# TensorE's order in the attention units: ring piece, scores, transposed scores, values

## The chip, the core and the metric

The kernel runs on one NeuronCore of a Trainium2 chip. The metric is the device time of one launch in microseconds (us), as the median of several runs. The result has to agree with a reference in fp32.

## The reference

One transformer block on 16 sequences of 256 tokens of width 256: cross attention with 16 heads of width 16 on a context of 256 tokens, then a feed-forward part with 8 experts (the 2 best of 8 for each token) and one shared expert.

```python
x = x + xattn(layernorm(x), ctx, ctx, mask, Wq, bq, Wk, bk, Wv, bv, Wo, bo)
x = x + ffn(layernorm(x), gate_w, experts_gate_up, experts_down, shared...)

def xattn(Q, K, V, mask, ...):
    q, k, v = Q @ Wq + bq, K @ Wk + bk, V @ Wv + bv      # 16 heads of 16
    scores = einsum('bhqd,bhkd->bhqk', q, k) / sqrt(16)
    scores = where(mask == 0, -1e9, scores)
    return einsum('bhqk,bhkd->bhqd', softmax(scores), v) @ Wo + bo

def ffn(x, ...):
    s = softmax(x @ gate_w.T); w = s * top2(s)
    out = sum over experts of w[e] * (silu(x @ G[e].T) * (x @ U[e].T)) @ D[e].T
    return out + sigmoid(x @ shared_gate.T) * shared_expert(x)
```

## The kernel before

The attention part takes the first 445 us or so, the feed-forward part the rest. The change touches the attention part alone.

All engines run the same two nested loops: iterations `i`, one for each sequence (batch) b plus a few at the end, and in each iteration eight units `u`. g = 8 i + u numbers the units. What runs in a unit is worked out ahead by the functions `units` and `uses` and by the tables `slots` and `lag`. In a steady unit TensorE does up to four things, in this order:

- **Scores S** (`scores`, L1129): unit n of batch b makes a tile of 128 query rows for 4 heads in a PSUM pair `ps_st`: 4 mask matmuls (L1126, 64x64 quarters, 512 columns), then 8 matmuls of q and k (L1145, 48x64, 256 columns). VectorE takes the row maximum of it (`tensor_reduce` into `mx`, L1019). S lags the unit number by 8 (`LAG_S`).
- **The ring piece**: one short job whose output goes to one of the two PSUM tiles `ps_m` (the "ring"; `wait_bank` waits until the piece two before has been read). By unit of the iteration: u=0 transposes of the maxima (mt, L1306) and the router with the ranks (rt, L1443, L1389 to L1393), u=1 and u=2 transposes of x and of the context (xt, ct, L1187), u=3 and u=4 the projections q and k (L1200, L1206; 14 matmuls of 128x256), u=5 the projection v (L1331, L1336; 14 such), u=6 transposes of the rows (ht, L1434), u=7 the output projection o (L1272, L1276; 14 such). ScalarE and VectorE read its output in the same unit of their own programs.
- **Transposed scores T** (`scores_t`, L1149): 4 mask matmuls and 8 matmuls of k and q (L1161) into the other PSUM pair. ScalarE takes the exponential of it (`p`, L822). T lags by 20 (`LAG_T`).
- **Values V** (`values`, L1165): every second unit (u = 0, 2, 4, 6), 16 fp32 matmuls (L1177) of the exponentials with v. V lags by 21 (`LAG_V`).

In the steady part every S uses the same pair and every T the other (`pair`). `wait_pair` lets S(n) start only when the maximum of S(n-1) has been taken, and T(n) only when the exponential of T(n-1) is done. VectorE's program in a unit is: the maximum of this unit's S (L1019), then normalisation or statistics if any, then its part of the ring piece (xt, ct L1069; q, k L1075; o L1035 to L1047; rt L1379 to L1400), then the parts of the routing (slots L1406 to L1409 in u=1, route L1359 to L1373 in u=5) and the row halves (L1093 in u=2, L1099 in u=4). ScalarE reads the ring piece first (L791, L797, L783) and then does the exponential. From iteration 7 on, GpSimd sends the rows of one batch to the experts' regions by four indirect DMAs (L1418), behind the slots of u=1.

S and T run together in the units g = 20 to 135, 116 units in 14.5 iterations. Before g = 20 only S runs, after 135 only T. From L1351 pieces of the shared expert fill the units behind g = 135.

Of the kernel before, what the change touches and what calls it, by code (L numbers as in the profile page):

```python
# [165 lines left out]
def attention(nc, sb, sem, xr, fwh, fwl, ident, moe, x, ctx, mask, w_in, bias_in, w_o, ffn_in, gate_in, ident_in,  # L166
# [4 lines left out]
    with ExitStack() as here:  # L171
# [99 lines left out]
        s_sub = sem("s_sub")  # L271
# [47 lines left out]
        def wait_bank(eng, k):  # L319

            if use[k] // 2:
                eng.wait_ge(s_free[use[k] % 2], use[k] // 2)
# [13 lines left out]
        for i in range(ITER):  # L336
            for u in range(8):
                s, st, _ = units(i, u)
# [535 lines left out]
        def _(eng):  # L874
# [117 lines left out]
            for i in range(ITER):  # L992
                for u in range(8):
# [18 lines left out]
                    s, _, _ = units(i, u)  # L1012
# [18 lines left out]
                    for kind, b in uses(i, u):  # L1031
                        if kind == "o":
                            eng.wait_ge(s_o, b + 1)
                            tiles = xr[:, TT * b:TT * b + TT, :]
                            eng.tensor_tensor(tiles, bank((kind, b))[:, :].rearrange("p (t d) -> p t d", t=TT), tiles,  # L1035
                                              ALU.add).then_inc(s_res, 1)
                            eng.wait_ge(s_res, b + 1)
                            eng.nop().then_inc(free((kind, b)), 1)
                            for tt in range(TT):
                                last = eng.bn_stats(f6[:, tt, :], xr[:, TT * b + tt, :])  # L1040
                            link(last)
                            if b >= 2:
                                eng.wait_ge(s_pow2, b - 1)
                            for tt in range(TT):
                                last = eng.bn_aggr(fmv[b % 2][:, tt, :], f6[:, tt, :])
                            link(last)
                            eng.nop().then_inc(s_st2, 1)  # L1047
                        elif kind == "rt":
                            eng.wait_ge(s_rt, b + 1)
                            logits(eng, link, moe, bank((kind, b)), s_sub)  # L1050
                            if b == 1:
                                eng.wait_ge(s_small, 64)
                            if b:
                                places(eng, link, moe, bank((kind, b)))
                            eng.nop().then_inc(free((kind, b)), 1)
                            if b and i >= NB:
                                slots_of(eng, link, moe, b - 1)
                        elif kind == "rk":
                            eng.wait_ge(s_rt, b + 1)
                            places(eng, link, moe, bank((kind, b)))  # L1060
                            eng.nop().then_inc(free((kind, b)), 1)
                            slots_of(eng, link, moe, b - 1)
                            eng.wait_ge(moe.f_c, 16)
                            eng.tensor_tensor(moe.after, moe.base, moe.lane.broadcast_to([P, NE]), ALU.add)\
                                .then_inc(moe.f_after, 1)
                        elif kind in ("xt", "ct"):
                            s_in, (hi, lo), s_out, s_used = (s_xh, xT, s_xl, s_q) if kind == "xt" else (s_ch, cT, s_cl, s_v)
                            eng.wait_ge(s_in, b + 1)
                            eng.tensor_tensor(lo[:, :], bank((kind, b))[:, :], hi[:, :], ALU.subtract).then_inc(s_out, 1)  # L1069
                            eng.wait_ge(s_out, b + 1)  # L1070
                            eng.nop().then_inc(free((kind, b)), 1)
                        elif kind in ("q", "k"):
                            s_in, hl, s_out = (s_qh, qhl, s_ql) if kind == "q" else (s_kh, khl, s_kl)
                            eng.wait_ge(s_in, b + 1)
                            eng.tensor_tensor(hl[:, :, 1, :], bank((kind, b))[:, :].rearrange("p (h t) -> p h t", h=2),  # L1075
                                              hl[:, :, 0, :], ALU.subtract).then_inc(s_out, 1)
                            eng.wait_ge(s_out, b + 1)
                            eng.nop().then_inc(free((kind, b)), 1)
# [39 lines left out]
        def _(eng):  # L1118
# [139 lines left out]
            for i in range(ITER):  # L1258
                for u in range(8):
                    s, st, pv = units(i, u)  # L1260
                    first = 8 * i + u > LAST_T + 1
                    if first:
                        shared_piece(i, u)
                    if s:
                        scores(*s)
                    for kind, b in uses(i, u):
                        if kind == "o":
# [71 lines left out]
                    if (i, u) == (0, 2):  # L1339
                        wait_bank(eng, "mask")  # L1340
                        eng.wait_ge(s_mbf, 1)
                        for kt in range(TT):
                            for qt in range(TT):
                                at = kt * SEQ + qt * P
                                last = eng.transpose(bank("mask")[:, at:at + P], nz[:, qt, kt * P:(kt + 1) * P], ident[:, :])
                        last.then_inc(s_mbT, 1)
                    if st:
                        scores_t(*st)
                    if pv and pv[1] % 2 == 1:
# [667 lines left out]
```

## Time and profile before

| | us |
|---|---|
| median of 3 runs | 831.08 |
| the runs | 829.6, 831.08, 833.85 |
| the profiled execution | 836.35 |
| its span in the trace | 834.3 |
| TensorE busy | 756.3 (91%) |
| VectorE busy | 542.1 (65%) |
| ScalarE busy | 394.2 (47%) |
| GpSimd busy | 338.8 (41%) |

The span is cut in 40 slices by the page; the shares of busy time below are in tenths of a slice. A slice is 21 us, a little less than one iteration of the attention loop.

```
PE   4789899999999999987989889999999999978987
DVE  6666688888888888976556777433333333456777
PEclk9879999999999999999998999999999999988999
```

In the attention part (slices 1 to 19) TensorE and VectorE are both nearly full. In the expert part TensorE alone is.

### The profile page before, as it was taken

The page shows a single profiled execution, that of the slowest core. Times are in us where ns is not written, and L with a number is a line of the kernel's source. Part 1 is how long each engine was busy: PE and PEld are TensorE (multiplying, and loading weights), DVE is VectorE, ACT ScalarE, POOL GpSimd, SP SyncE. Part 2 cuts the span into 40 slices and gives each one's busy share as a digit, 9 for nine tenths or more (in the row PEclk, how much of TensorE's full clock was granted, in tenths as well). Part 3 has the DMA queues.
Part 4 walks back from the last instruction along what each step waited for, and adds up shares of the span by engine and source line. Part 5 has one row for each costly group of instructions (what it writes and reads, how often), then busy time and mean ns, then how long its engine had stood idle before and what let it go on. Part 6 is the DMA issues. An engine that isn't in the chain of part 4 may idle for free.

```text
span 834.3 us, 21927 instructions
## 1 busy us (share of the span) xinstructions
PE 756.3 (91%) x8123; PEld 465.6 (56%) x8123; DVE 542.1 (65%) x1174; ACT 394.2 (47%) x679; POOL 338.8 (41%) x504
## 2 busy tenths in 40 slices
PE   4789899999999999987989889999999999978987
PEld 3445555555555555543446446677777777634554
DVE  6666688888888888976556777433333333456777
ACT  4125556556556555654634543444444444312232
POOL 6232233544556455455466250121212122475661
PEclk9879999999999999998999999999999999988999
DMA  5654555544454445446342233889989888542742
GB/s 173 176 153 124 177 159 156 176 139 120 142 162 147 143 131 151 132 142 171 103 131 58 77 108 80 157 169 170 163 167 168 171 159 156 139 126 77 223 123 71
DMA packets 164234, 118.26 MB, mean 142 GB/s; under 512 B 108450, under 2 KB 143522, under 8 KB 164132
## 3 DMA queue, kind: packets, MB, share of 16 engines
q1 hardware_dynamic: 145844, 79.65, 40.1%
q0 software_dynamic: 10272, 28.88, 11.4%
q10 hardware_dynamic: 8016, 8.33, 3.1%
q8 instruction: 69, 1.13, 0.6%
q14 instruction: 33, 0.27, 0.1%
HBM read 52.78 MB, written 38.14 MB: 109 GB/s over the span
## 4 chain that ended last, share of the span: by engine, by line
PE 56%; DVE 23%; issue 7%; another core or an unknown queue 5%; DMA 4%; ACT 3%; SPq 2%; DVEq 0%; ACTq 0%
PE ps_st L1915 15%; PE ps_st L1486 12%; DVE mx L1019 9%; PE ps_m L1930 8%; PE ps_st L1126 4%; PE ps_m L1497 3%; PE ps_o L1497 2%; PE ps_o L1177 2%; PE ps_st L1145 2%; PE ps_m L1200 2%; DVE arena L1075 1%; DMA qk_scratch<-arena 1%; PE ps_st L1497 1%; PE ps_st L1161 1%
## 5 line engine op out<-in xcount | busy, mean ns | idle before, releaser
L1019 DVE TENSOR_REDUCE mx<-ps_st 128x4 f32<-128x1024 f32 x128 | 155.5, 1216 | 44.9 <-PE ps_st L1145 26.7
L822 ACT ACTIVATE p<-ps_st 128x1024 f32<-128x1024 f32 x128 | 131.0, 1024 | 90.2 <-PE ps_st L1161 79.8
L1915 PE MATMUL ps_st<-fwh,p 128*128 x568 | 137.9, 313 | 1.4 <-DMA p<-expert_rows 1.4
L1687 POOL DMA_DIRECT2D sorted_out<-p x71 | 38.4, 541 | 181.6 <-ACT p L1744 178.0
L1418 POOL DMA_INDIRECT expert_rows<-hrow,slot x64 | 65.2, 1018 | 75.9 <-DVE slot L1409 55.8
L1915 PE MATMUL ps_st<-fwl,p 128*128 x284 | 88.8, 313 | 0.0
L1126 PE MATMUL ps_st<-maskq,identb 64*64 64x512 bf16 x512 | 53.6, 409 | 25.1 <-DVE mx L1019 16.8
L1486 PE MATMUL ps_st<-q,arena 128*128 128x512 f16 x264 | 68.1, 412 | 6.5 <-issue 6.2
L1915 PEld LDWEIGHTS ps_st<-fwh,p 128*128 128x128 f16 x568 | 55.6, 98 | 28.5 <-issue 2.0
L1486 PE MATMUL ps_st<-qk,arena 128*128 128x512 f16 x264 | 61.9, 387 | 3.5 <-DVE qk L938 1.6
L1695 POOL DMA_INDIRECT p<-sorted_out,xn x52 | 52.9, 1016 | 28.0 <-issue 14.9
L1126 PE MATMUL ps_st<-mb_k,identb 64*64 64x512 bf16 x256 | 52.7, 408 | 12.0 <-ACT p L822 8.5
L1744 ACT ACTIVATE p<-ps_m 128x256 f32<-128x256 f32 x71 | 27.2, 383 | 70.4 <-PE ps_m L1930 67.9
L1836 DVE TENSOR_TENSOR qk<-ps_st,maskq 128x352 f32<-128x352 f32 x36 | 18.9, 524 | 60.6 <-PE ps_st L1915 60.5
L1836 DVE TENSOR_TENSOR qk<-ps_st,vx 128x352 f32<-128x352 f32 x35 | 18.4, 525 | 59.9 <-PE ps_st L1915 59.9
L1200 PE MATMUL ps_m<-arena 128*128 128x256 f16 x256 | 54.0, 283 | 0.8 <-ACTq L745 0.4
L1126 PE MATMUL ps_st<-turned_k,identb 64*64 64x512 bf16 x256 | 52.7, 409 | 0.0
L1486 PEld LDWEIGHTS ps_st<-q,arena 128*128 128x128 f16 x264 | 26.8, 104 | 44.2 <-issue 20.7
L1126 PEld LDWEIGHTS ps_st<-maskq,identb 64*64 64x64 bf16 x512 | 14.7, 104 | 62.6 <-DVE mx L1019 40.3
L1177 PE MATMUL ps_o<-p,vx 128*17 128x256 f32 x704 | 48.6, 396 | 0.0
L1486 PEld LDWEIGHTS ps_st<-qk,arena 128*128 128x128 f16 x264 | 25.1, 99 | 36.2 <-issue 7.9
L797 ACT ACTIVATE arena<-ps_m 128x512 f16<-128x512 f32 x32 | 19.0, 595 | 54.9 <-PE ps_m L1206 32.8
(240 smaller groups left out, 1786.5 us busy)
## 6 DMA issues: line engine op xcount, KB each, us to landing
sorted_out<-p POOLq DMA_DIRECT2D x71, 128.0 KB, 2.9
qk_scratch<-arena SPq DMA_DIRECT2D x32, 256.0 KB, 2.6
arena<-ffn_dram SPq DMA_DIRECT2D x15, 544.0 KB
qk<-qk_scratch SPq DMA_DIRECT2D x44, 128.0 KB, 2.9
arena<-ctx_dram SPq DMA_DIRECT2D x16, 256.0 KB
hT_dram<-hT ACTq DMA_DIRECT2D x16, 256.0 KB
out_dram<-xr SPq DMA_DIRECT2D x16, 256.0 KB
xr<-x_dram SPq DMA_DIRECT2D x7, 512.0 KB, 4.2
```

The source lines that it names most:

```text
L822: eng.activation(expo[n % 4][:, :, :], ps_st[pair["T", n]][:, :].rearrange("p (h q) -> p h q", h=4), ACT.Exp, scale=SCALE).then_inc(s_e, 1)
L1019: eng.tensor_reduce(mx[b % 2][:, qt, :].rearrange("p (h g j) -> p h g j", h=2, g=HG)[:, :, hg, :], ps_st[pair["S", 8 * b + n]][:, :].rearr ...
L1126: mm(ps[to, 2 * hh * SEQ:2 * (hh + 1) * SEQ], identb[rows, rows], bias[rows, :].unsqueeze(1).broadcast_to([64, 2, SEQ]), start=True, stop= ...
L1177: last = mm(ps_o[32 * j:32 * j + DK + 1, hg * SEQ:(hg + 1) * SEQ], vx[b % 3][:, kt, 4 * hg + j, :], expo[(8 * b + 2 * hg + kt) % 4][:, 2 * ...
L1200: mm(oo, w[:, at:at + P], srcT[xl][:, dc * SEQ:(dc + 1) * SEQ], start=dc == 0 and (wl, xl) == TERMS[0], stop=False)
L1418: eng.indirect_dma_start(expert_rows, bass.IndirectOffsetOnAxis(moe.slot[:, j, n:n + 1], 0), hrow[:, tt, :], None).then_inc(moe.s_sc[b % 3 ...
L1486: last = eng.matmul(o[:, :], moe.sw[:, wl, at:at + P], moe.hT[blk % 2][:, :, xl, dc, :], start=dc == 0 and (wl, xl) == (0, 0), stop=dc == ...
L1497: last = eng.matmul(o, (hh, hl)[xl][:, c, j * P:(j + 1) * P], moe.sw[:, wl, at:at + D], start=c == 0 and (wl, xl) == (0, 0), stop=c == NC ...
L1687: eng.dma_start(sorted_out[k * P:(k + 1) * P, :], ys[k % 3][:, :]).then_inc(r_st[k % 3], 16)
L1695: eng.indirect_dma_start(ya[n % NGB][:, j, :], None, sorted_out, bass.IndirectOffsetOnAxis(packed[:, j, n:n + 1], 0)).then_inc(r_ga[n % NG ...
L1915: last = mm(o[:, 0:INTER], xgT[k % NXG][:, xl, dc, :], (fwh, fwl)[wl][:, bass.ds(e, 1), w0 + dc * INTER:w0 + (dc + 1) * INTER], start=dc = ...
L1930: last = mm(ps_d[2 + b % 2][:, 0:D], turned(b)[:, xl, c, :], (fwh, fwl)[wl][:, bass.ds(e, 1), at:at + D], start=c == 0 and (wl, xl) == (0, ...
```

## The change

In units in which both S and T run, TensorE does S after the ring piece, directly ahead of T. In units with S alone (g = 8 to 19) the order stays. The second hunk adds a wait on VectorE: for batch 0 alone, the PSUM tile of the router is only given free after the subtraction that reads it (`s_sub`) has ended.

```diff
@@ vector: kind == "rt" @@
                             if b:
                                 places(eng, link, moe, bank((kind, b)))
+                            else:
+                                eng.wait_ge(s_sub, 1)
                             eng.nop().then_inc(free((kind, b)), 1)
@@ tensor @@
                     if first:
                         shared_piece(i, u)
-                    if s:
+                    if s and not st:
                         scores(*s)
                     for kind, b in uses(i, u):
...
                         last.then_inc(s_mbT, 1)
+                    if s and st:
+                        scores(*s)
                     if st:
                         scores_t(*st)
                     if pv and pv[1] % 2 == 1:
```

## Rows read from the trace of the kernel before

**Rows 1.** The page, part 1: busy us (share of span) and instructions of two engines.

```profile
PE 756.3 (91%) x8123; PEld 465.6 (56%) x8123; DVE 542.1 (65%) x1174; ACT 394.2 (47%) x679; POOL 338.8 (41%) x504
```

**Rows 2.** Windows view, two iterations: length, each engine's busy us (count), clock, DMA.

```profile
106.20:128.40 22.20, 21.40 (x333) 12.42 (x331) 18.15 (x29) 14.43 (x20) 9.19 (x17) 1.00 0.57 166
...
298.20:322.30 24.10, 22.37 (x359) 12.92 (x347) 20.53 (x48) 14.38 (x22) 12.77 (x21) 1.00 0.46 143
```

**Rows 3.** Waits view, whole span: who waited for whom, us, times, longest.

```profile
DVE mx L1019 <- PE ps_st L1145: 26.7, 26, 2.2
...
PE ps_st L1126 <- DVE mx L1019: 17.6, 27, 2.6
```

**Rows 4.** Timeline, TensorE, 111 to 125 us: start, length, line, tiles, shapes, count.

```profile
111.28 0.66 PE L1187 MATMUL ps_m<-ident,xn 128*128 128x128 f32 x4
111.86 0.40 PE L1126 MATMUL ps_st<-mb_k,identb 64*64 64x512 bf16 x2
...
112.67 0.41 PE L1126 MATMUL ps_st<-maskq,identb 64*64 64x512 bf16 x4 [0.18 <-DVE mx L1019]
...
113.82 0.40 PE L1126 MATMUL ps_st<-mb_k,identb 64*64 64x512 bf16 x2
...
114.38 1.06 PE L1177 MATMUL ps_o<-p,kv 128*17 128x256 f32 x16
115.37 0.41 PE L1126 MATMUL ps_st<-maskq,identb 64*64 64x512 bf16 x4
...
117.56 0.40 PE L1126 MATMUL ps_st<-mb_k,identb 64*64 64x512 bf16 x2
...
118.03 0.39 PE L1126 MATMUL ps_st<-maskq,identb 64*64 64x512 bf16 x4
...
124.18 0.39 PE L1161 MATMUL ps_st<-qk 49*64 49x256 f16 x8
124.40 0.39 PE L1126 MATMUL ps_st<-maskq,identb 64*64 64x512 bf16 x4
124.62 0.39 PE L1145 MATMUL ps_st<-qk 48*64 48x256 f16 x8
124.94 0.62 PE L1434 MATMUL ps_m<-identh,hrow 128*128 128x128 f16 x8
125.70 0.40 PE L1126 MATMUL ps_st<-mb_k,identb 64*64 64x512 bf16 x2
```

**Rows 5.** Timeline, VectorE, the maxima of units 0, 1, 3, 4, 6, 7, 0.

```profile
109.43 1.22 DVE L1019 TENSOR_REDUCE mx<-ps_st 128x4 f32<-128x1024 f32 x1 [0.22 <-DVE fmv L1045]
111.39 1.22 DVE L1019 TENSOR_REDUCE mx<-ps_st 128x4 f32<-128x1024 f32 x1 [0.74 <-PE ps_st L1145]
...
116.13 1.22 DVE L1019 TENSOR_REDUCE mx<-ps_st 128x4 f32<-128x1024 f32 x1
...
119.27 1.23 DVE L1019 TENSOR_REDUCE mx<-ps_st 128x4 f32<-128x1024 f32 x1
...
125.06 1.22 DVE L1019 TENSOR_REDUCE mx<-ps_st 128x4 f32<-128x1024 f32 x1 [1.38 <-PE ps_st L1145]
...
128.29 1.16 DVE L1019 TENSOR_REDUCE mx<-ps_st 128x4 f32<-128x1024 f32 x1
...
131.64 1.22 DVE L1019 TENSOR_REDUCE mx<-ps_st 128x4 f32<-128x1024 f32 x1 [0.22 <-PE ps_m L1306]
```

**Rows 6.** Timeline, 303 to 313 us: GpSimd, TensorE, VectorE, ScalarE around the scatter.

```profile
303.68 1.09 POOL L1418 DMA_INDIRECT expert_rows<-hrow,slot  x1 [4.49 <-DVE slot L1409]
...
304.47 0.39 PE L1145 MATMUL ps_st<-qk 48*64 48x256 f16 x8
...
306.43 1.23 DVE L1019 TENSOR_REDUCE mx<-ps_st 128x4 f32<-128x1024 f32 x1 [0.85 <-remote]
...
308.70 0.60 ACT L797 ACTIVATE arena<-ps_m 128x512 f16<-128x512 f32 x1 [4.31 <-remote]
...
310.69 0.40 PE L1126 MATMUL ps_st<-mb_k,identb 64*64 64x512 bf16 x2 [0.45 <-ACT p L822]
...
313.10 1.22 DVE L1019 TENSOR_REDUCE mx<-ps_st 128x4 f32<-128x1024 f32 x1
```

## The prediction

> **What bounds the kernel now.** I read the page's busy times first, then the windows of single iterations, the waits, and the timeline of TensorE and VectorE side by side for one iteration. TensorE is busy 91% of the span [rows 1]. That alone doesn't make it the bound of the attention part. One iteration early on, ahead of GpSimd's scatters, takes 22.2 us with 21.40 us of TensorE and 18.15 of VectorE; one later takes 24.1 us with 22.37 and 20.53 [rows 2]. Both engines are nearly full, and each waits for the other: VectorE 26.7 us in total for scores, TensorE 17.6 us in total for the maximum [rows 3]. This is the sign of a ring of work through both. The ring is this: S of a unit can start when the maximum of the last S has been taken, and the maximum can start when S is done. From the start of a maximum to the start of the next S are 1.28 us (111.39 to 112.67) [rows 4, 5], and from the start of S to the start of its maximum 0.66 (124.40 to 125.06) [rows 4, 5]. A unit has on average 22.2 / 8 = 2.8 us, so the bare ring of 1.94 us has 0.8 us to spare. The rest of the unit is the other work of VectorE behind the maximum, or the other work of TensorE between two S. Whichever is longer in that unit sets its length. The bound therefore changes from unit to unit, and it is the placement of work that counts, not the sum of it.
>
> **Part 1: the changes of tile form.** S and T both work in 64x64 quarters, the ring pieces in 128x128 form, and V in 128x17 form. Without a change of form the last eight matmuls of T are followed after 0.22 us by the masks of S (124.18 to 124.40); with a change, the same eight matmuls of S are followed after 0.32 us by ht (124.62 to 124.94) [rows 4]. A change costs 0.10 us of TensorE. Before, two units hold S, ring, T, V, S, ring, T, with T and the next S directly behind each other: six changes. After, they hold ring, S, T, V, ring, S, T: five. So 58 changes go in 116 units, 58 x 0.10 = 5.8 us, if all of it lay on the path. That from V to a ring piece is in no row; V to S takes 0.99 us from start to start (114.38 to 115.37) [rows 4]. I take 0.99 for V and a ring piece too, since it is the nearest row, and keep 0.89 (no change paid) as the low end.
>
> A drain at each change is what the Trainium skill states ("TensorEngine Tiling (Array Packing)", section Key Properties: changing the tiling mode, not only the tile, drains TensorE). By that rule the reordering could only help, by the 5.8 us above, and the time would be 825.3. Whether it helps is left to the ring below.
>
> **Part 2: what lies between two S.** The lengths, start to start [rows 4]: S directly ahead of T 0.47 (as T ahead of S, 117.56 to 118.03); T ahead of V or a ring piece 0.56 (113.82 to 114.38); V 0.99; transposes of x or the context 0.58 (111.28 to 111.86); ht 0.76 (124.94 to 125.70). From S at 115.37 to T at 117.56 are 2.19, of which S is 0.56, so the projection q is 1.63; k, v and o have as many matmuls of the same shape, and I take 1.63 for them. Before, the ring piece of unit u lies between S(u) and S(u+1); after, that of unit u+1 does. V runs in even units. So before, V shares its interval with the light pieces mt/rt, ct and ht, and once with k. After, it shares it with those of the odd units: xt, q, v, o, three of them heavy. From S to S:
> - units 2 to 3: before 0.56 + 0.58 + 0.56 + 0.99 = 2.69 (measured 115.37 - 112.67 = 2.70 [rows 4]); after 0.47 + 0.56 + 0.99 + 1.63 = 3.65
> - units 3 to 4: before 0.56 + 1.63 + 0.47 = 2.66; after 0.47 + 0.56 + 1.63 = 2.66
> - units 4 to 5: before 0.56 + 1.63 + 0.56 + 0.99 = 3.74; after 3.65
> - units 5 to 6: before 2.66; after, with ht, 0.47 + 0.56 + 0.76 = 1.79
> - units 6 to 7: before 0.56 + 0.76 + 0.56 + 0.99 = 2.87; after, with o, 3.65
>
> The sum over the iteration falls by the four changes, but the long intervals now stand where VectorE has little other work, and the short ones are lifted to 1.94 by the bare ring.
>
> **Part 3: one early iteration walked through.** Time 0 is the maximum of unit 0. S1 starts when that maximum is done, at 1.28, and its maximum at 1.28 + 0.66 = 1.94. S2 starts at 1.94 + 1.28 = 3.22. S3 = 3.22 + 3.65 = 6.87, on TensorE; its maximum at 7.53. S4 = 6.87 + 2.66 = 9.53. The maximum of unit 4 is held by VectorE, 3.14 us behind that of unit 3 (116.13 to 119.27) [rows 5]: 10.67, and the next S would be free at 11.95. S5 = 9.53 + 3.65 = 13.18, later than that, so TensorE sets it; maximum at 13.84. S6 = 13.84 + 1.28 = 15.12 (TensorE would be ready at 13.18 + 1.79 = 14.97). S7 = 15.12 + 3.65 = 18.77, maximum at 19.43. From there to the next unit 0 VectorE needs 3.35 us (128.29 to 131.64) [rows 5], within which mt, rt and S0 fit: 22.78. The iteration before took 131.64 - 109.43 = 22.21 [rows 5]. The change costs 0.57 us in an early iteration, take 0.6. With V at 0.89 the three heavy intervals give 0.3 back and leave 0.3. There are 4.5 iterations of this kind ahead of the first scatter (half of batch 1, and batches 2 to 5): 2.7 us.
>
> **Part 4: the later iterations.** While GpSimd issues its four indirect DMAs (first at 303.68), what TensorE has done comes up late: the last matmuls of S3 start at 304.47 and last 0.39, and VectorE, idle, gets them only at 306.43; ScalarE gets q at 308.70; and T of unit 4 starts at 310.69, having waited for the exponential [rows 6]. That lateness is why these iterations take 24.1 us [rows 2]. How the new order meets it no row shows. Upper bound: T4 can't start before 310.69, and S5 now stands behind T4, V and v: 310.69 + 0.56 + 0.99 + 1.63 + 0.66 = 314.53 for its maximum, against 313.10 [rows 6], 1.4 us worse. Lower bound: nothing comes late any more, and the iteration takes 23.0, near the early one's sum, 1.0 better. Between them: T3 now follows S3 directly, 0.47 behind it and no longer 2.19, while S3 itself is 0.95 later by part 2, so T3 is 0.8 us earlier (0.47 + 0.95 - 2.19) and its exponential lets T4 go earlier by up to that, or by one call of GpSimd (1.1 us long [rows 6]) if the reports come in such steps. That leaves 1.4 - 1.0 = 0.4 us worse. I take it, since this half of the ring is the one that the rows show to be late. There are 10 such iterations (batches 6 to 15): 4.0 us.
>
> **The rest at nothing.** The moved S issues no DMA, and moves past no queue but TensorE's. What reads the ring pieces on ScalarE and VectorE finds them ready earlier: VectorE still does the maximum first, so the pieces of ring output are not taken sooner except where it waited for them. mt waits for the maximum of unit 7 and now stands ahead of S0, which waited for the same; the 0.6 to 0.8 us that it adds ahead of S0 lie under the 3.35 us that VectorE needs there; without that cover it would cost that much in each iteration. The new wait of VectorE on `s_sub` comes once, for batch 0, behind a subtraction on 16 columns that the engine has just issued. Behind it stand the release of a PSUM tile and the rest of that unit. I bound it by 0.1 and 0.3 us and count nothing. After the attention part all work hangs on the end of it, so what it loses is passed on.
>
> **Sum.** 2.7 + 4.0 = 6.7 us. Against the profiled execution's own 836.35 us that is 843.1; the median of the runs is 5.3 us below the profiled one, and 831.08 + 6.7 = 837.8.
>
> **Rivals.**
> - *TensorE is the bound throughout, and the saved changes of form come off* (chance 0.2). For it: TensorE is busy 21.40 of 22.2 us [rows 2]. Against it: VectorE gives it the next S to do only 1.28 us behind each maximum, and TensorE waits for that 27 times [rows 3]. It decides as soon as VectorE's idle time ahead of the maxima does not grow. Price 58 x 0.10 = 5.8 us, 825.3 us.
> - *The order is only rotated* (chance 0.27). Between two S and between two T the same kinds of work lie as before; if the later iterations get back from earlier T and earlier ring pieces what the early ones lose (0.27 us in each of 10 against 2.7), the sum is nothing: 831, and 829 to 835 with V's bounds. It would show as early iterations of 22.8 and later ones of 23.8.
> - *T4 is as late as before and drags V, v and S5 with it in every later iteration* (chance 0.13). Price 10 x 1.4 + 2.7 = 16.7 us, 847.8 us.
> - *The reordering isn't what it says*: where S and T don't run together it doesn't apply, 12 of 128 units; 116 of 128 are reordered, so this is no case of its own.
>
> **How the numbers follow.** The forecast, early iterations 0.3 to 0.8 us longer and later ones 0.1 to 0.9 longer, gives 834 to 843 and has a chance of 0.4. With the case of late T4 and the edge of rotation that is slower by over 0.5% (about 4.2 us, the least that a measurement of this kernel can tell from no change) with 0.53; within 0.5% 0.27; faster by more 0.20. The likeliest time is 837.8. The range takes in the dear case with some room and most of the cheap one: 826 to 850.
>
> **What would show it.** Right: VectorE's idle time ahead of the maxima for want of scores rises well above 26.7 us, mostly in units 3, 5 and 7; TensorE's S to S interval from unit 2 to 3 goes from 2.7 to about 3.65; TensorE's own busy time falls by some 5 us; early iterations take 22.8 us. Wrong: early iterations at or under 22.2 us, or maxima that still follow at the old distance in units 3 and 7, or later iterations near 23. The largest unknown is when TensorE's reports come up during the scatters.

## The result and the profile after

| | before | after |
|---|---|---|
| median of the runs, us | 833.70 (10 runs, 829.6 to 838.18) | 856.44 (10 runs, 849.78 to 861.64) |
| the profiled execution, us | 836.35 | 861.14 |
| its span, us | 834.3 | 859.0 |
| last exponential of the attention part ends at, us | 444.7 | 467.5 |
| start of the maxima of batch 6 and of batch 15, us | 154.3, 370.2 | 153.5, 392.5 |

The ratio is 1.0269 (95% interval 1.0232 to 1.0306): slower, by 22.7 us on the medians. In what follows the medians take in all executions, and the ratios leave out slow ones (more than 1.5% above the fastest of the same kernel), which matters in experiments 6, 13 (whose five fast ones have a median of 844.68 us) and 4 (whose profile is of a slow one). The forecast was 6.7 us, and the range ended at 850. Of the 24.7 us that the span grew, 22.8 are there when the last exponential ends. They arise between batch 6 and the start of batch 15, in the iterations that hold the scatters: those take 239.0 us instead of 215.9, 23.1 more.

The page's part 1 and the clock line of its part 2, to be set beside [rows 1]:

```profile
PE 759.0 (88%) x8123; PEld 473.7 (55%) x8123; DVE 539.7 (63%) x1174; ACT 393.5 (46%) x679; POOL 338.8 (39%) x504
...
PEclk9789999999999999998999999999999999987998
```

TensorE has the same instructions and is not less busy but 2.7 us more, in a longer span. In a program in which changes of form were saved, that already says that something else costs TensorE time. The windows view of the kernel after: one early iteration (batch 4), then batch 10 and batch 11, then the whole stretch of batches 6 to 14. Columns as in [rows 2]; the number after the engines is the granted clock.

```profile
107.60:130.20 22.60, 20.60 (x338) 12.83 (x326) 17.56 (x29) 13.95 (x20) 8.87 (x17) 1.00 0.56 173
258.70:283.70 25.00, 21.53 (x355) 13.21 (x346) 20.37 (x48) 14.31 (x22) 12.61 (x21) 1.00 0.44 137
283.70:311.00 27.30, 23.09 (x351) 13.77 (x347) 20.39 (x47) 14.31 (x22) 12.60 (x21) 0.94 0.43 125
153.50:392.50 239.00, 206.44 (x3131) 123.68 (x3126) 180.95 (x412) 129.06 (x198) 112.71 (x178) 0.94 0.45 132
```

And the stretch of batches 6 to 14 in the kernel before:

```profile
154.30:370.20 215.90, 200.12 (x3131) 116.56 (x3123) 181.81 (x413) 129.31 (x198) 113.23 (x178) 1.00 0.49 146
```

Three things are to be seen. At full clock TensorE is less busy than before in a like iteration: 20.60 against 21.40 us early, 21.53 against 22.37 late [rows 2]. So TensorE does save, some 0.8 us in each. Yet the iterations are longer: 22.6 against 22.2 and 25.0 against 24.0. And there are now iterations of a second kind, of 27.3 us at a mean clock of 0.94. The kernel before had a clock of 1.00 through the whole stretch of 215.9 us; after, it is 0.94 over 239.0.

The lengths of the eight steps, from the start of one maximum to that of the next, in us. "Late" is a typical iteration with scatter; the last line is batch 11, with a fall of the clock.

| step | 0-1 | 1-2 | 2-3 | 3-4 | 4-5 | 5-6 | 6-7 | 7-0 | sum |
|---|---|---|---|---|---|---|---|---|---|
| before, batch 4 | 1.96 | 2.04 | 2.70 | 3.14 | 3.20 | 2.59 | 3.22 | 3.36 | 22.2 |
| after, batch 4 | 1.96 | 1.97 | 3.62 | 3.15 | 3.11 | 1.96 | 3.62 | 3.22 | 22.6 |
| before, late (10) | 2.01 | 2.52 | 3.70 | 3.70 | 2.93 | 3.52 | 2.47 | 3.19 | 24.0 |
| after, late, full clock (10) | 2.49 | 2.49 | 4.42 | 3.15 | 3.37 | 3.62 | 2.36 | 3.14 | 25.0 |
| after, late, with a fall (11) | 4.05 | 2.49 | 4.43 | 3.15 | 4.11 | 3.61 | 2.36 | 3.14 | 27.3 |

The waits view, to be set beside [rows 3]: who waited for whom, us in total, times, longest.

```profile
ACT p L822 <- PE ps_st L1163: 107.7, 108, 5.7
DVE mx L1019 <- PE ps_st L1147: 78.9, 70, 2.8
```

VectorE's wait for scores rose from 26.7 to 78.9 us. In the kernel before, ten more waits ahead of the maxima stand under another name, `remote`, and belong to it as well:

```profile
DVE mx L1019 <- remote: 10.9, 10, 3.2
```

That makes 37.6 us before. It is TensorE, or what lies in TensorE's queue ahead of S, that now comes last.

### The profile page after: what moved, and what is told of

It is laid out like the page before. It is cut to its first block, busy times and chain, and to the rows that moved or that the text cites. A ratio compares the mean times of both kernels' runs of the same rounds, so it can differ in the third digit from the quotient of the medians.

```text
span 859.0 us, 21927 instructions
## 1 busy us (share of the span) xinstructions
PE 759.0 (88%) x8123; PEld 473.7 (55%) x8123; DVE 539.7 (63%) x1174; ACT 393.5 (46%) x679; POOL 338.8 (39%) x504
## 4 chain that ended last, share of the span: by engine, by line
PE 63%; DVE 19%; issue 8%; ACT 4%; another core or an unknown queue 3%; DMA 1%; SPq 1%; DVEq 0%; ACTq 0%
PE ps_st L1919 14%; PE ps_st L1490 10%; PE ps_m L1934 8%; DVE mx L1019 8%; PE ps_o L1179 6%; PE ps_st L1128 6%; PE ps_m L1202 3%; PE ps_m L1338 2%; PE ps_m L1501 2%; PE ps_st L1147 2%; PE ps_o L1501 2%; PE ps_st L1163 2%; ACT p L822 1%; PE ps_m L1189 1%
## 5 line engine op out<-in xcount | busy, mean ns | idle before, releaser
L1019 DVE TENSOR_REDUCE mx<-ps_st 128x4 f32<-128x1024 f32 x128 | 155.7, 1218 | 82.9 <-PE ps_st L1147 78.9
L1128 PE MATMUL ps_st<-maskq,identb 64*64 64x512 bf16 x512 | 55.7, 425 | 22.4 <-DVE mx L1019 21.3
L1490 PE MATMUL ps_st<-q,arena 128*128 128x512 f16 x264 | 66.3, 399 | 8.9 <-issue 7.8
L1128 PE MATMUL ps_st<-mb_k,identb 64*64 64x512 bf16 x256 | 51.5, 398 | 13.5 <-ACT p L822 11.9
L1748 ACT ACTIVATE p<-ps_m 128x256 f32<-128x256 f32 x71 | 27.2, 383 | 69.6 <-PE ps_m L1934 67.2
L1179 PE MATMUL ps_o<-p,vx 128*17 128x256 f32 x704 | 54.0, 431 | 0.0
L1490 PEld LDWEIGHTS ps_st<-qk,arena 128*128 128x128 f16 x264 | 25.4, 99 | 36.0 <-issue 7.1
L641 POOL CAST fwh<-arena 128x272 f16<-128x272 f32 x60 | 22.2, 407 | 48.7 <-DMA arena<-ffn_dram 48.7
```

The source lines that it names most:

```text
L1019: eng.tensor_reduce(mx[b % 2][:, qt, :].rearrange("p (h g j) -> p h g j", h=2, g=HG)[:, :, hg, :], ps_st[pair["S", 8 * b + n]][:, :].rearr ...
L1128: mm(ps[to, 2 * hh * SEQ:2 * (hh + 1) * SEQ], identb[rows, rows], bias[rows, :].unsqueeze(1).broadcast_to([64, 2, SEQ]), start=True, stop= ...
L1179: last = mm(ps_o[32 * j:32 * j + DK + 1, hg * SEQ:(hg + 1) * SEQ], vx[b % 3][:, kt, 4 * hg + j, :], expo[(8 * b + 2 * hg + kt) % 4][:, 2 * ...
L1490: last = eng.matmul(o[:, :], moe.sw[:, wl, at:at + P], moe.hT[blk % 2][:, :, xl, dc, :], start=dc == 0 and (wl, xl) == (0, 0), stop=dc == ...
```

## The experiments

The rows call for two accounts. The first, mine, is theory 1 in each expectation as it stood at that time, and the others there are its rivals. It says that the order itself costs the time, in two ways: V and a projection now stand together between two S, and a quiet stretch of TensorE ahead of S0 makes its clock fall. The main rival is that the late reports during GpSimd's scatters do it and that the order is harmless without them. Each run is compared with the kernel before on the same chip.

**Unit 0 of a late iteration.** TensorE in the kernel after, 307 to 315 us (timeline; columns as in [rows 4]):

```profile
307.50 0.39 PE L1163 MATMUL ps_st<-qk 49*64 49x256 f16 x8
309.20 0.38 PE L1308 MATMUL ps_m<-ident,mx 128*16 128x128 f32 x2 [1.31 <-DVE mx L1019]
309.76 0.18 PE L1447 MATMUL ps_m<-gh,hT 128*128 128x9 f16 x1 [0.18 <-DVEq L1038]
...
310.27 0.41 PE L1128 MATMUL ps_st<-maskq,identb 64*64 64x512 bf16 x4
...
311.07 0.65 PE L1163 MATMUL ps_st<-qk 49*64 49x256 f16 x8
311.65 1.91 PE L1179 MATMUL ps_o<-p,vx 128*17 128x256 f32 x16
313.49 1.00 PE L1189 MATMUL ps_m<-ident,xn 128*128 128x128 f32 x4
314.41 0.41 PE L1128 MATMUL ps_st<-maskq,identb 64*64 64x512 bf16 x4
...
315.10 0.39 PE L1163 MATMUL ps_st<-qk 49*64 49x256 f16 x8
```

T7 ends at 307.9. Then TensorE waits 1.31 us for the maximum of unit 7, does two transposes, waits for VectorE to free the ring's tile, does 17 narrow matmuls, and reaches S0 only at 310.27. In that iteration the clock falls to half of full speed (1.2 GHz instead of 2.4): the same V takes 1.91 us, which takes 1.06 at full clock, and T 0.65 instead of 0.39. The next S is late by what this costs, and step 0 to 1 takes 4.06 us. The windows view has the granted clock of that stretch:

```profile
311.00:314.00 3.00, 3.00 (x31) 1.20 (x24) 1.79 (x6) 1.02 (x1) 0.89 (x2) 0.50 0.03 8
```

Experiment 1 fills that stretch: ten matmuls whose output is overwritten go into mt's tile ahead of the wait for the maximum.

```diff
                             wait_bank(eng, (kind, b))
+                            if st and s:
+                                eng.wait_ge(s_idb, 2)
+                                for _ in range(10):
+                                    mm(bank((kind, b))[:, 0:2 * P], identh[:, :], moe.tri[:, :], start=True, stop=True)
                             eng.wait_ge(s_mx, 8 * b + 8)
```

> The changed kernel, with ten matmuls of 128x256 (about 1.1 us of TensorE) put into unit 0 ahead of the wait for the maximum of unit 7. Their output goes to the ring tile that the mt transposes then overwrite, so nothing else changes. Theory 1 (the fall of the clock is a large part of the loss, and the quiet stretch of TensorE between T of unit 7 and S of unit 0 brings it about): no stretch at half clock from 150 to 370 us, the six iterations of 26 to 27.4 us become 25.0, the step from the maximum of unit 0 to that of unit 1 is 2.4 to 2.5 us in all of them and never 4.06; median 843 to 847 us. Theory 2 (the time is lost by placement and late reports, the clock only falls along with it): the iterations stay at 26 to 27 us and the median at 856 us.

Measured: 863.96 us against 844.53, ratio 1.0219 (1.0154 to 1.0284). Step 0 to 1 is 2.49 in every late iteration and none has a fall there, as expected; the time is not. The falls went to unit 4 (at 193, 220, 299, 326 and 353 us), where step 4 to 5 became 5.7 us. Windows view, an iteration without and one with a fall, and V in unit 4:

```profile
233.30:259.20 25.90, 22.79 (x367) 14.20 (x358) 20.44 (x48) 14.31 (x22) 12.64 (x21) 1.00 0.46 132
285.10:312.30 27.20, 24.20 (x365) 14.77 (x357) 20.09 (x48) 14.40 (x22) 12.62 (x21) 0.94 0.43 125
```

```profile
298.57 1.91 PE L1179 MATMUL ps_o<-p,vx 128*17 128x256 f32 x16
```

There is thus a second quiet stretch, ahead of T4. It lies behind a late report. The filling also costs something by itself: an iteration without a fall takes 25.9 us here instead of 25.0, as step 4 to 5 is 4.1 us instead of 3.4. The total therefore doesn't tell what the falls at unit 0 were worth.

**The late reports.** The kernel after around a scatter, in four timelines. GpSimd and VectorE:

```profile
318.50 1.09 POOL L1422 DMA_INDIRECT expert_rows<-hrow,slot  x1 [6.52 <-DVE slot L1413]
...
322.49 0.96 POOL L1422 DMA_INDIRECT expert_rows<-hrow,slot  x1 [0.30 <-issue]
```

```profile
317.59 1.22 DVE L1019 TENSOR_REDUCE mx<-ps_st 128x4 f32<-128x1024 f32 x1
...
322.01 1.23 DVE L1019 TENSOR_REDUCE mx<-ps_st 128x4 f32<-128x1024 f32 x1 [1.62 <-PE ps_st L1147]
```

TensorE and ScalarE:

```profile
320.24 0.39 PE L1147 MATMUL ps_st<-qk 48*64 48x256 f16 x8
...
320.68 0.39 PE L1163 MATMUL ps_st<-qk 49*64 49x256 f16 x8
...
324.68 0.40 PE L1128 MATMUL ps_st<-mb_k,identb 64*64 64x512 bf16 x2 [0.76 <-ACT p L822]
```

```profile
323.51 1.02 ACT L822 ACTIVATE p<-ps_st 128x1024 f32<-128x1024 f32 x1 [2.81 <-remote]
```

The last matmuls of S3 start at 320.24; VectorE, idle for 1.62 us, starts on their maximum only at 322.01. Those of T3 start at 320.68; ScalarE, idle for 2.81, gets them at 323.51, and T4 waits for that exponential till 324.68. V, v and S5 stand behind T4.

Experiments 2 and 3 take the scatters' indirect DMAs out of the kernel after and of that before.

```diff
-            eng.indirect_dma_start(expert_rows, bass.IndirectOffsetOnAxis(moe.slot[:, j, n:n + 1], 0),
-                                   hrow[:, tt, :], None).then_inc(moe.s_sc[b % 3], 16)
+            at = (TOPK * n + j) * P
+            eng.dma_start(expert_rows[at:at + P, :], hrow[:, tt, :]).then_inc(moe.s_sc[b % 3], 16)
```

> The changed kernel with the four indirect DMAs of a batch replaced by four plain DMAs of GpSimd of the same 128 KB each, to fixed rows. The experts then work on other rows than they should, with the same tiles and sizes; a zero fill of the rows at the start costs DMA time there, so iterations 7 and later are to be compared, not the total. Theory 1 (indirect DMAs of GpSimd delay TensorE's reports): no report of TensorE later than 0.2 us; the step from the maximum of unit 2 to that of unit 3 falls from 4.42 to 3.6 us, iterations at full clock from 25.0 to 23.8 us. Theory 2 (the reports are late because of the DMA traffic or of the order itself): the step stays at 4.4 and the iterations at 25.0.

> The kernel before with the same replacement of the indirect DMAs by plain ones. Theory 1: the step from unit 2 to unit 3 falls from 3.65 to 2.8 us, iterations 7 to 14 from 24.0 to about 22.6 us; the difference between the two orders is then that of the early iterations and of the longer maxima chain, 1.0 to 1.3 us an iteration. Theory 2: iterations stay at 24.0 us.

Measured: 864.03 us (ratio 1.0221) after, 847.10 (1.0024, 0.9984 to 1.0064) before. The filling with zeros at the start puts off the attention part by 26 to 29 us, so these totals say nothing against the kernels with indirect DMAs; what counts is the iteration and the difference of the two, 16.9 us (experiment 2 has only two runs). No report comes late in either. Windows of two late iterations of the kernel after and of one of that before:

```profile
255.30:278.70 23.40, 21.26 (x355) 13.28 (x351) 20.42 (x47) 14.60 (x22) 10.88 (x21) 1.00 0.52 147
278.70:303.30 24.60, 21.47 (x355) 13.38 (x351) 22.19 (x47) 14.67 (x22) 11.40 (x21) 1.00 0.46 138
```

```profile
273.20:296.20 23.00, 21.79 (x355) 13.01 (x347) 21.09 (x47) 14.63 (x22) 11.40 (x21) 1.00 0.51 148
```

The whole stretch of batches 6 to 14, experiment 2 and then 3:

```profile
182.90:401.70 218.80, 195.43 (x3135) 120.96 (x3127) 190.39 (x413) 131.63 (x198) 99.54 (x178) 0.98 0.49 144
```

```profile
180.30:387.20 206.90, 197.04 (x3131) 116.85 (x3123) 185.97 (x412) 131.62 (x198) 99.65 (x178) 1.00 0.53 153
```

Two answers. The late reports belong to the indirect DMAs: plain ones of the same size don't bring them. And the rival, that the order is harmless without them, falls: without any late report the new order still costs 11.9 us in these nine iterations, against 23.1 with them, and still has falls, though only two (at 328 and 352 us). At 1.6 us a fall (the price comes from experiment 13 below) that leaves 8.7 us, about 1.0 in an iteration, as much as with late reports (25.0 against 24.0). So the late reports add little at full clock; with them there are eight falls and not two.

**The old order put back in units 7 and 0** (experiment 4):

```diff
-                    if s and not st:
+                    if s and (not st or u in (0, 7)):
                         scores(*s)
...
-                    if s and st:
+                    if s and st and u not in (0, 7):
                         scores(*s)
```

> The changed kernel, but S stays ahead of the ring piece in units 7 and 0. Theory 1 (the clock falls because mt, which waits for the maximum of unit 7, stands ahead of S0 and o no longer fills the time before T7): no fall of the clock from 150 to 370 us, step 0 to 1 back at 2.0 to 2.1 us, iterations 24.4 to 24.8 us, median 841 to 846 us. Theory 2 (the heavy pieces q, k, v ahead of S make the loss, the clock is incidental): iterations stay at 26 us or more, median above 850 us.

Measured: ratio 1.0139 (1.0038 to 1.0239). The early iteration is back at 22.06 us; the falls are again at unit 4 and not at unit 0, and an iteration with one takes 27.2.

```profile
257.40:284.60 27.20, 23.18 (x355) 13.69 (x347) 20.20 (x48) 14.52 (x22) 12.70 (x21) 0.94 0.44 126
```

So the fall in unit 0 needs mt and rt ahead of S0: with the old order there, in this run and in experiments 8 and 9 below, none comes at unit 0. The one in unit 4 doesn't need it.

**V moved to the odd units** (experiments 5 and 6), to part it from the projections:

```diff
-            for late in (LAG_S, LAG_T, LAG_V):
+            for late in (LAG_S, LAG_T, LAG_V + (g < 134)):
...
-            g = 8 * i + u - LAG_V - 7
+            g = 8 * i + u - (LAG_V + (8 * i + u < 134)) - 7
```

> The changed kernel with V (and what follows it on ScalarE) one unit later, so in odd units instead of even ones, up to unit 133; then as before. Between two S it now lies beside the light pieces xt/ct, k, ht and mt. Theory 1 (the loss at full clock is V and a heavy ring piece in one interval between two S): the step from the maximum of unit 2 to that of 3 falls from 3.62 to 3.0 us or less, an early iteration (batch 4) takes 22.3 us instead of 22.6, the step 4 to 5 falls below 3.1 early. Theory 2 (the order S directly ahead of T is what costs, wherever V is): the early iteration stays at 22.6 us or more with step 2 to 3 at 3.6. The later iterations depend on the scatter's late reports; no number is claimed beyond 24 to 26 us.

> The kernel before with V one unit later in the same way, so that there V lies beside q, v and o. Theory 1 (the companion of V between two S decides): the early iteration of batch 4 grows from 22.2 to about 22.5 us, with the steps 3 to 4, 5 to 6 and 7 to 0 longer and 4 to 5 shorter; the sign is the opposite of the run on the changed kernel. Theory 2: no change, 22.2 us.

Measured: 875.39 (ratio 1.0468, 1.0399 to 1.0538) and 866.17 (1.0331, 1.0255 to 1.0407). In the kernel after step 2 to 3 fell to 2.70 and 4 to 5 to 2.71 us as expected, but both kernels got a new wait: the normalisation is now later, and the output projection waits for GpSimd. That costs over 2 us in each iteration and hides the comparison, so these two settle nothing of the rest.

```profile
290.24 0.28 PE L1274 MATMUL ps_m<-bhl,tri 128*128 128x256 f16 x1 [2.59 <-POOL onl L675]
```

**Both quiet stretches filled** (experiment 7): the filler of experiment 1, and the projection k once more between S and T of unit 4, with the same result.

```diff
                         scores(*s)
+                        for kind, b in uses(i, u):
+                            if kind == "k":
+                                project(kind, b, WK, cT, ones[:, 0:1].broadcast_to([P, SEQ]), 1).then_inc(s_k, 1)
                     if st:
                         scores_t(*st)
```

> The changed kernel with TensorE kept busy in both quiet stretches: ten matmuls ahead of mt's wait in unit 0, and in unit 4 the projection k computed a second time between S and the T that waits for the late exponential (1.5 us, the same values into the same tile; the report of k comes after it). Theory 1 (each fall of the clock needs a quiet stretch ahead of it, and there are two, so that filling one moved the fall to the other): no stretch at half clock from 150 to 370 us, all iterations from batch 7 on at 25.0 to 25.9 us, ratio to the kernel before 1.010 to 1.018. Theory 2 (the falls come anyway): stretches at half clock remain and iterations of 27 us with them.

Measured: 859.72, ratio 1.0316 (1.0247 to 1.0386). Of falls the expectation held: there is none from 150 to 372 us, and the iterations of batches 7 to 13 all take 25.8 or 25.9. The total did not, since the second k also lengthens the early iterations, where nothing was to be won (batch 4 takes 24.36 us instead of 22.60).

```profile
289.20:315.00 25.80, 24.30 (x379) 15.36 (x375) 20.42 (x47) 14.59 (x22) 12.63 (x21) 1.00 0.46 132
```

**The new order where the ring piece is light** (experiment 8): only in units 1, 2 and 6. **Only in unit 3** (experiment 9), where q and V come together. **In all units but 5** (experiment 10). **None, only the added wait of VectorE** (experiment 11). The edits are one condition each, here of experiment 9:

```diff
-                    if s and not st:
+                    if s and (not st or u not in (3,)):
                         scores(*s)
...
-                    if s and st:
+                    if s and st and u in (3,):
                         scores(*s)
```

> The new order in units 1, 2 and 6 alone (ring pieces xt, ct, ht), the old order in the others. Theory 1 (only a heavy ring piece ahead of S delays VectorE): early iterations 21.9 to 22.2 us, later ones 23.5 to 24.3, ratio 0.99 to 1.005. Theory 2 (any S behind its ring piece costs): ratio about 3/8 of the changed kernel's, 1.01.

> The new order in unit 3 alone (V of unit 2 and the projection q ahead of S3), the old one in all other units. Theory 1 (placement): in the early iteration of batch 4 the step from unit 2 to 3 grows from 2.70 to 3.62 us and is partly taken back in the next step, iteration 22.2 to 22.6; in the later ones the step 2 to 3 is 3.6 to 4.4 us, iterations 24.0 to 24.8 without a fall of the clock; ratio 1.003 to 1.010. Theory 2 (no single unit matters, it is the whole order): ratio 1.000 with iterations of 22.2 and 24.0.

> The new order in all units but 5, so that S5 does not stand behind v after a late T4. Theory 1 (the late exponential holds T4, and T4, V and v hold S5): the step 4 to 5 of the later iterations falls from 3.37 to 4.1 us to 2.7 to 3.0, iterations without a fall of the clock from 25.0 to 24.3 us, ratio 1.014 to 1.022. Theory 2 (S5 is held by something else): step and ratio as in the changed kernel, 1.027.

> The kernel before with the second hunk alone, the wait of VectorE on the subtraction of batch 0. All theories: no difference, ratio 0.997 to 1.003; it is one wait of under 0.3 us.

Measured:

| | us | ratio, 95% | batch 4 | late, full clock | falls from 150 to 372 us |
|---|---|---|---|---|---|
| 8, units 1, 2, 6 | 835.19 | 1.0027 (0.9996 to 1.0059) | 22.07 | 24.3 | 0 |
| 9, unit 3 | 852.58 | 1.0222 (1.0148 to 1.0296) | 23.42 | 24.8 | 5 |
| 10, all but 5 | 851.13 | 1.0187 (1.0115 to 1.0259) | 23.02 | 24.6 to 25.4 | 4 |
| 11, wait only | 835.18 | 1.0010 (0.9975 to 1.0045) | 22.21 | 24.0 | 0 |

The windows of a late iteration of experiments 8 and 9:

```profile
274.20:298.50 24.30, 22.07 (x355) 12.98 (x347) 20.39 (x48) 14.31 (x22) 12.69 (x21) 1.00 0.47 139
```

```profile
286.30:312.70 26.40, 23.55 (x355) 13.66 (x347) 20.77 (x47) 14.66 (x22) 12.71 (x21) 0.94 0.42 126
```

One unit is enough: with the new order in unit 3 alone the loss is nearly the whole. The maxima of units 2 and 3 of batch 4 in that run:

```profile
114.59 1.23 DVE L1019 TENSOR_REDUCE mx<-ps_st 128x4 f32<-128x1024 f32 x1
118.84 1.22 DVE L1019 TENSOR_REDUCE mx<-ps_st 128x4 f32<-128x1024 f32 x1 [1.47 <-PE ps_st L1147]
```

The step is 4.25 us. In unit 2 the old order puts ct behind S2, in unit 3 the new one puts q ahead of S3, so S 0.56 + ct 0.58 + T 0.56 + V 0.99 + q 1.63 = 4.32 us lie between the two starts (lengths of the prediction's part 2). My expectation had left ct out of that sum. The changed kernel has no interval of this length early on (3.62), so the run shows that one unit can lose as much, not that unit 3 is the whole of the changed kernel's loss. For the same reason experiment 10, which cured unit 5 (step 4 to 5 is 2.65), hurt before S6, where v and ht now come together (in batch 4 step 5 to 6 is 2.61 instead of 1.96, and 6 to 7 3.83 instead of 3.62). The added wait costs nothing that can be measured, as the prediction had it.

**The scatter split** (experiments 12 to 16): two of the four indirect DMAs stay where they were, the other two go behind GpSimd's subtraction of the low halves of o. In experiment 16 each goes to a place of its own.

```diff
-                    scatter(eng, moe, b, hrow[b % 3], expert_rows)
+                    scatter(eng, moe, b, hrow[b % 3], expert_rows, 0)
...
                     last.then_inc(s_onl, 1)
+                if 0 <= i - 7 < NB:
+                    scatter(eng, moe, i - 7, hrow[(i - 7) % 3], expert_rows, 1)
```

> The kernel before with GpSimd's four indirect DMAs of a batch split in two and two, the second pair behind its multiplication, weight casts and low halves in the same iteration. Theory 1 (TensorE's reports are late while indirect DMAs are being issued): reports are late only for the time of each pair; units 3 and 4 lose less and iterations fall from 24.0 to 23.2 to 23.8 us, unless the second pair hits another tight unit; ratio 0.985 to 1.0. Theory 2 (the lateness belongs to units 3 and 4, not to the DMAs): 24.0 us, reports late in the same places.

> The changed kernel with the indirect DMAs of a batch split two and two as in the run on the kernel before. Theory 1 (late reports make the quiet stretches, and these the falls of the clock; the rest is placement): step 2 to 3 falls from 4.42 to 3.2 to 3.6, iterations at full clock 23.5 to 24.5 us instead of 25.0, fewer falls of the clock between 150 and 370 us than the eight of the changed kernel; ratio 1.005 to 1.018. Theory 2 (the new order's loss has nothing to do with the reports): the loss against the kernel before with the same split stays 2.7%, ratio 1.016 or more with as many falls.

> The same, with the ten filling matmuls ahead of mt in unit 0. Theory 1: no fall of the clock at unit 0 and no late T4 behind which another could come, so none from 150 to 370 us; iterations 23.5 to 24.5 us, all alike; ratio 1.003 to 1.012. Theory 2: falls remain, iterations over 25 us.

> The new order in units 1, 2 and 6 alone, with the scatter split. The order is worth nothing by itself (1.003 in its own run): as the kernel before with the split, ratio 0.985 to 0.995, if the gain of the split does not hang on the order.

> The kernel before with the four indirect DMAs of a batch at four places of GpSimd's iteration, one each (first, behind the multiplication of the shares, behind the high halves of the weights, behind the low share). Theory 1 (reports are late only while calls follow each other, the longer the row of calls the later): the latest report comes under 1.6 us late instead of 2.4 to 3.2, iterations 22.8 to 23.4 us, ratio 0.975 to 0.99. Theory 2 (each call costs the same wherever it is): as with two pairs, 23.4 us, 0.99.

Measured:

| | order | us | ratio, 95% | late, full clock | falls from 150 to 372 us |
|---|---|---|---|---|---|
| 12 | before, split in two | 825.77 | 0.9899 (0.9833 to 0.9965) | 23.4 | 0 |
| 13 | after, split in two | 852.20 | 1.0119 (1.0067 to 1.0171) | 24.65 | 5 |
| 14 | after, filler of 1, split in two | 839.63 | 1.0044 (1.0013 to 1.0075) | 24.65 | 0 |
| 15 | units 1, 2, 6, split in two | 828.83 | 0.9937 (0.9893 to 0.9982) | 23.8 to 24.4 | 0 |
| 16 | before, split in four | 823.15 | 0.9843 (0.9792 to 0.9895) | 22.3 to 23.6 | 0 |

GpSimd in experiment 12, one iteration:

```profile
272.54 1.05 POOL L1421 DMA_INDIRECT expert_rows<-hrow,slot  x1 [4.49 <-DVE slot L1412]
273.89 1.06 POOL L1421 DMA_INDIRECT expert_rows<-hrow,slot  x1 [0.30 <-issue]
...
283.59 1.03 POOL L1421 DMA_INDIRECT expert_rows<-hrow,slot  x1 [0.15 <-issue]
284.93 0.96 POOL L1421 DMA_INDIRECT expert_rows<-hrow,slot  x1 [0.30 <-issue]
```

Windows of a late iteration of experiments 12, 14 and 16, one fence each:

```profile
267.10:290.50 23.40, 22.25 (x355) 13.04 (x347) 20.57 (x48) 14.58 (x22) 13.00 (x21) 1.00 0.49 146
```

```profile
276.20:300.90 24.70, 22.68 (x369) 14.24 (x361) 21.37 (x48) 14.50 (x22) 13.31 (x21) 1.00 0.47 138
```

```profile
248.20:270.60 22.40, 21.82 (x353) 12.97 (x347) 20.47 (x48) 14.51 (x22) 13.19 (x21) 1.00 0.49 152
```

With the same split and without falls the two orders stand 24.65 - 23.4 = 1.25 us apart in an iteration (12 and 14; the iterations of 13 without a fall take 24.65 too, so the filler adds nothing here): the placement by itself. In experiment 13 an iteration with a fall takes 26.24, so a fall costs 26.24 - 24.65 = 1.6 us. Its falls are at unit 0 (step 0 to 1 is 4.07) and are gone with the filler (14). None is at unit 4, where experiment 1, with the same filler and the scatter in one piece, had all of its own: those need the late report. Experiment 16 beats both kernels, and from 150 to 370 us none of its reports is more than 0.9 us late, where the kernel before has up to 2.9. Why a report is late, inside the chip, no run shows.

## Why the prediction came out as it did

**The bound and the ring: right.** Steps are set by the fuller of two intervals, and the sum of TensorE's work says little: it fell by 0.8 us in each iteration while the iterations grew. Experiment 9 shows it most plainly, where a single unit loses about as much as the whole change.

**Part 1, changes of form: right in sign, half of what TensorE saved, nothing on the path.** The rival that would have given 825 was right that TensorE does less, 21.40 to 20.60 us. Four changes at 0.10 were to give 0.4 us in an iteration and TensorE is 0.8 less busy; what the other 0.4 is, no run separates. The Trainium skill ("TensorEngine Tiling (Array Packing)", section Key Properties) states that a change of mode drains TensorE; the trace agrees in sign, with less of TensorE per iteration for fewer changes. VectorE's waits went the other way, which was the point from which that rival was said to decide.

**Parts 2 and 3, the intervals and the early iteration: right for one iteration, too many of them counted.** Steps of 3.65 were expected from unit 2 to 3 and from 6 to 7; they are 3.62. V and a ring piece take 0.99 (the value taken, not the low end), as the interval from S2 to S3 of batch 4 in the kernel after shows:

```profile
110.80 0.41 PE L1128 MATMUL ps_st<-maskq,identb 64*64 64x512 bf16 x4 [0.31 <-DVE mx L1019]
...
111.80 1.06 PE L1179 MATMUL ps_o<-p,kv 128*17 128x256 f32 x16
112.79 0.28 PE L1202 MATMUL ps_m<-arena 128*128 128x256 f16 x1
...
114.42 0.41 PE L1128 MATMUL ps_st<-maskq,identb 64*64 64x512 bf16 x4
```

Batches 3, 4 and 5 grew by 0.55, 0.39 and 0.64 us, for 0.57 forecast, 1.6 us in all. Batch 2 did not grow: it takes 21.22 us, against 21.19 in experiment 11, which has the old order. The first o comes only at 102.1 us, so that batch has no heavy piece from unit 6 to 7. The term of 2.7 us was thus about 1 too large. In the span even these 1.6 us don't show: in batches 1 and 2 the granted clock was 0.83 and 1.00 after and 0.74 and 0.95 before, and batch 6 begins at 153.5 us after and at 154.3 before.

**Part 4, the later iterations: this step failed.** It took 0.4 us more for each, between bounds of -1.0 and +1.4. Batches 6 to 14 took 215.9 us and now take 239.0, so 23.1 / 9 = 2.6 us each, beyond the upper bound. Two terms make it up:
- *Placement, mis-sized.* A late iteration at full clock grew by 25.0 - 24.0 = 1.0 us. Step 2 to 3 grew by 0.7, as V and q stand ahead of S3 here too, and step 4 to 5 by 0.4; step 3 to 4 gave 0.55 back. The argument that T3 would be earlier and free T4 earlier did not bear: T3's report came 2.4 us late (321.07 to 323.51), and T4 still waited for its exponential. So the case of late T4 was at work in part. 9 x 1.0 = 9 us.
- *A term that wasn't in the sum: TensorE's clock.* Eight times in batches 6 to 14 it fell, where it never did before. At 1.6 us each (experiment 13) that is 13 us. Together with the first term this accounts for 22 of the 23.1. In batches 8, 11 and 13 T4 is later as well, as T3's report is 3.2 us late there: step 4 to 5 grows from 3.4 to 4.1, and to 6.2 in batch 13, which has two falls.

**"The rest at nothing", mt ahead of S0: wrong.** I had 0.6 to 0.8 us of it hidden under the 3.35 us that VectorE needs between the maxima of units 7 and 0. In an early iteration it is hidden (3.22 us). In a late one S0's maximum comes no later either (3.15 us behind that of unit 7), but the next step pays: T0, V and xt now stand behind it, and step 0 to 1 takes 2.43 to 2.49 instead of 2.00, half a microsecond in each. The prediction's list of intervals began at unit 2 and left this one out; by its own lengths 0.47 + 0.56 + 0.99 + 0.58 = 2.60 us lie between S0 and S1, more than the bare ring's 1.94. And the same stretch is where the clock falls. The page that bears on it is "TensorE: Matmul & The Clock Gate" of the Trainium skill (Part 1), by which activity of the engine holds its clock at 2.4 GHz and want of it lets the clock drop to 1.2. The rows agree, V at 1.06 and 1.91 us; filling the stretch (experiments 1, 7, 14) took the falls at unit 0 away.

**The second hunk: right**, 1.0010 in experiment 11.

**The other rivals.** "The order is only rotated" asked for early iterations of 22.8 and later ones of 23.8; they are 22.6 and 25.0 or more, and it falls with the later ones. "T4 is as late as before and drags V, v and S5 with it" came nearest in time, 847.8, and its mechanism is in the rows (T4 at 324.68, waiting for the exponential), but it isn't the whole: without late reports the order still costs 16.9 us on the medians, and 11.9 of the 23.1 us in batches 6 to 14 (experiments 2 and 3).

**Still open.** Not every iteration with the quiet stretch has a fall: batches 7 and 10 have the same order and none. What decides between them no run tells. Nor is it shown why one fall, at unit 4, takes the place of that at unit 0 once this is filled. Some 2 us of the span arise behind the attention part, where half-clock stretches differ from one execution to the next (around 745 to 780 us, after has one of 17.1 us, below; before has two of 6.8); they were not tested.

```profile
764.80:781.90 17.10, 11.97 (x27) 2.94 (x26) 6.96 (x14) 2.63 (x5) 9.27 (x10) 0.50 0.33 104
```

## What to carry to other kernels

When two engines hand one tile to and fro, sum what lies in the queue between two hand-overs for each unit, not for the loop: two heavy pieces that come to lie in one interval cost even where the total falls, and mixing the old order in some units with the new in others can make an interval longer than in either (4.25 us in experiment 9). Moving a waiting instruction ahead of the work that used to follow it also makes a quiet stretch of TensorE: look whether the granted clock, 1.00 now, has anything to lose there, and put its price (here 1.6 us a fall) in the range. And spread indirect DMAs out over GpSimd's program where others wait closely on TensorE: that was worth 1.6% here, more than any order of TensorE that was tried.

## What was not expected of the hardware

- **Reports that come late.** While GpSimd issues indirect DMAs, VectorE and ScalarE got TensorE's results 1.2 to 3.3 us after they were done; with plain DMAs from GpSimd none came late (experiments 2 and 3), and with the four indirect ones spread out none more than 0.9 us (experiment 16, 150 to 370 us).
- **Falls of the clock in a kernel that is busy all the time.** TensorE is 88% busy over the span and still falls to 1.2 GHz; what it did before such a fall was wait and run a few short matmuls, from 307.9 to 310.27 in batch 12.
- **VectorE held up beside GpSimd.** In one of experiment 2's longer iterations a pair of `tensor_scalar` took 2.45 us, which takes 0.73 elsewhere; it ended 0.16 us behind a GpSimd multiplication that had started meanwhile (288.25 against 288.09). Step 2 to 3 was 4.4 us there instead of 3.1.

```profile
285.80 2.45 DVE L1102 TENSOR_SCALAR xn<-xr,fmv,frstd 128x256 f32<-128x256 f32 x2 [0.26 <-DVE arena L1078]
```

```profile
286.67 1.42 POOL L674 TENSOR_TENSOR rb<-oj,rb 128x256 f32<-128x256 f32 x2
```
